# Two additions per tile of a gated MLP move from Pool to VectorE

**Trace summary.** The page is one execution under the profiler, slowest core; times in us unless marked ns, Lnnn a source line. Parts: engine busy times, 40 slices in busy tenths (PEclk is TensorE's granted clock), DMA queues, the critical chain, the costliest instruction groups (busy, mean ns, idle before and its releaser), DMA issues.

```text
span 284.5 us, 4213 instructions
## 1 busy us (share of the span) xinstructions
PE 274.7 (97%) x1333; PEld 226.5 (80%) x1333; DVE 210.1 (74%) x298; ACT 135.6 (48%) x201; POOL 147.8 (52%) x230
## 2 busy tenths in 40 slices
PE   7999999999979999999999999999999999999993
PEld 5676787888868778888888888888888888888881
DVE  2784989799996499969976886867649559655372
ACT  4753243543368736653654554525266345433232
POOL 0144897446320387699767443308699753444200
PEclk9999999999999999999999999999999999999999
DMA  6976823742700022663342433004962321324003
GB/s 172 380 203 192 195 89 106 215 137 67 205 6 0 0 76 82 163 165 89 88 149 96 136 90 116 3 0 108 253 172 97 96 91 37 111 56 168 0 0 147
DMA packets 18815, 32.41 MB, mean 114 GB/s; under 512 B 5354, under 2 KB 7018, under 8 KB 18410
## 3 DMA queue, kind: packets, MB, share of 16 engines
q1 hardware_dynamic: 17898, 30.65, 36.8%
q0 software_dynamic: 896, 1.51, 2.3%
HBM read 29.53 MB, written 4.85 MB: 121 GB/s over the span
## 4 chain that ended last, share of the span: by engine, by line
PE 65%; DVE 14%; ACT 4%; issue 2%; DVEq 0%
PE bank L424 18%; PE bank L425 18%; PE bank L426 18%; PE bank L436 5%; PE bank L443 4%; DVE xc L1076 2%; ACT tgu_stack L821 2%; DVE x_sum L1143 2%; DVE gs L1076 2%; DVE t_raw L1076 1%; DVE x_sum L1145 1%; DVE ws L1076 1%; DVE w_split L1076 1%; DVE t_own L1156 1%; DVE xb L1076 1%
## 5 line engine op out<-in xcount | busy, mean ns | idle before, releaser
L1512 POOL TENSOR_TENSOR s<-s,s 128x512 f32<-128x512 f32 x11 | 19.3, 1759 | 48.0 <-ACT s L925 48.0
L425 PE MATMUL bank<-actv,dns 128*128 128x512 f32 x88 | 34.5, 392 | 0.0
L424 PE MATMUL bank<-actv,dns 128*128 128x512 f32 x88 | 34.5, 392 | 0.0
L426 PE MATMUL bank<-actv,dns 128*128 128x512 f32 x88 | 34.3, 389 | 0.0
L1076 DVE TENSOR_TENSOR dns<-dn_raw,dns 128x512 fp32r<-128x512 f32 x22 | 15.9, 722 | 20.8 <-ACT dns L821 20.7
L1438 POOL TENSOR_TENSOR wraw<-wraw 128x256 f32<-128x256 f32 x33 | 29.0, 894 | 0.9
L821 ACT ACTIVATE dns<-dn_raw 128x512 fp32r<-128x512 f32 x22 | 13.8, 628 | 29.8 <-PE bank L426 22.2
L1076 DVE TENSOR_TENSOR ws<-wraw,ws 128x1792 fp32r<-128x1792 f32 x11 | 23.4, 2126 | 1.1 <-ACT ws L821 1.1
L1076 DVE TENSOR_TENSOR gs<-gs_raw,gs 32x1024 fp32r<-32x1024 f32 x11 | 22.3, 2033 | 0.5 <-ACT gs L821 0.3
L1486 POOL CAST adn<-adn_raw 128x64 fp32r<-128x64 f32 x22 | 8.8, 402 | 25.3 <-PE bank L436 25.3
L821 ACT ACTIVATE ws<-wraw 128x1792 fp32r<-128x1792 f32 x11 | 18.7, 1699 | 1.9 <-PE bank L443 1.9
(11 more groups left out here) (189 smaller groups left out, 758.2 us busy)
## 6 DMA issues: line engine op xcount, KB each, us to landing
wraw<-in_w SPq DMA_DIRECT2D x22, 256.0 KB, 3.1
gs_raw<-b_tiles SPq DMA_DIRECT2D x44, 128.0 KB, 2.8
dn_raw<-in_w SPq DMA_DIRECT2D x22, 256.0 KB, 2.7
x_sum<-in_xt SPq DMA_DIRECT2D x8, 256.0 KB, 6.6
out_t<-x_sum SPq DMA_DIRECT2D x8, 256.0 KB, 2.3
b_tiles<-in_l2b SPq DMA_DIRECT2D x8, 176.0 KB
w_raw<-in_w SPq DMA_DIRECT2D x4, 256.0 KB, 6.4
w_raw<-in_w SPq DMA_DIRECT2D x1, 1024.0 KB, 8.8
```

The costliest lines, as they stand in the source:

```text
L424: nc.tensor.matmul(psum, w_hi_, x_hi_, start=start, stop=False, skip_group_check=True)
L425: nc.tensor.matmul(psum, w_hi_, x_lo_, start=False, stop=False, skip_group_check=True)
L426: return nc.tensor.matmul(psum, w_lo_, x_hi_, start=False, stop=stop, skip_group_check=True)
L1512: nc.gpsimd.tensor_tensor(s5, s5, s7, ALU.add).then_inc(s57_done, 1)
```

**Old kernel.**

| | before |
|---|---|
| time, median of 3 | 285.22 us |
| the profiled execution's own time | 286.43 us |
| its span in the profile | 284.5 us |
| TensorE (PE) busy | 274.7 us, 97% |
| VectorE (DVE) busy | 210.1 us, 74% |
| ScalarE (ACT) busy | 135.6 us, 48% |
| Pool busy | 147.8 us, 52% |
| Pool, first addition (L1512), 11 times | 19.3 us, 1759 ns each |
| Pool, second addition (L1514), 11 times | 17.7 us, 1611 ns each |

**Computes.**

```python
gate = lora_add(einsum('bnh,fh->bnf', x, W_gate), x, A_gate, B_gate)
up   = lora_add(einsum('bnh,fh->bnf', x, W_up),   x, A_up,   B_up)
act  = jax.nn.silu(gate) * up
down = lora_add(einsum('bnf,hf->bnh', act, W_down), act, A_down, B_down)
x = x + down
```

**Patch.** The two additions that make `s5 + s7 + s1` for a tile go from Pool's list to VectorE's. For tiles 0 and 1 they stand after the addition of up's first half (and a split), and from tile 2 on after the split of the adapters' next block and before the gate addition. Pool's list keeps the weight sums of tiles 4 to 10, now without the additions between them.

```diff
@@ VectorE
+            def rest_of(f):
+                ve.wait_ge(s5_kept, f + 1)
+                ve.wait_ge(s7_kept, f + 1)
+                s5, s7 = ((s5_0, s7_0), (s5_1, s7_1))[f == 1]
+                v.tensor_tensor(s5, s5, s7, ALU.add).then_inc(s57_done, 1)
+                ve.wait_ge(s57_done, f + 1)
+                v.tensor_tensor(s5, s5, s1[f % 2], ALU.add).then_inc(rest_done, 1)
...
             up0_of(0)
             split_w(2)
+            rest_of(0)
             up1_of(0)
             u2_of(1)
...
             up0_of(1)
             split_gs(2)
+            rest_of(1)
             up1_of(1)
...
                     split_gs(f + 1)
+                rest_of(f)
                 gate1_of(f)
                 acts_of(f)
@@ Pool
-            def sum_rest(f):
...
-            sum_rest(0)
-            sum_rest(1)
-            for f in range(2, NF):
-                if f + 2 < NF:
-                    sum_w(f + 2)
-                sum_rest(f)
+            for f in range(4, NF):
+                sum_w(f)
```

**Effect.** Run time went up by 0.78%.

The changed kernel takes 288.22 us (median of 20 executions) against 285.90 us (20 executions of the kernel before, timed beside it). The ratio is 1.0078, with a 95% interval of 1.0056 to 1.0100: slower by 2.3 us between the medians. The profiled execution of the changed kernel took 290.0 us, with a span of 288.3 us.

The account below looks back on a forecast made before the run. The prediction took TensorE to set the pace in the gate and up products, with VectorE having time in hand. It added 1.5 us for the late u of tile 1 to 285.2 us: 286.7 us, between 285.0 and 288.4.

Parts of the forecast that it names:

- The largest single loss: Change from tile 0 to tile 1: tile 0's two additions on VectorE delay u and TensorE by about 1.5 us.
- The tiles in the middle: Nine steady tiles: about 1.4 us of moved additions per tile fit VectorE's idle gaps, so no gain or loss.
- the additions of tile 1 still meet their reader in time: Opening of the stage: tile 1's additions come 6 us after tile 0's and were given no loss.
- What the sum left out: The sum, for the whole kernel: 285.2 us plus 1.5 us for the late u gives 286.7 us.
- The strongest way to the other side: Not slower: without Pool's share VectorE's splits and products shorten, hiding the extra work; about 285.0 us, no separate chance given.

**Why the prediction was right, and where it fell short.**

**The main cause: the additions of the first two tiles came into a stretch in which VectorE's queue has no room.** In the kernel before VectorE was busy for 13.74 of the 14 us from 101 to 115 us. The four additions of tiles 0 and 1 added 3.2 us there (0.68, 0.69, 1.12 and 0.69 us in the changed kernel), and TensorE, which waits for later results of the same queue, became late. The kernel took 288.22 us against 285.90 us (ratio 1.0078, 1.0056 to 1.0100). With the additions of tiles 0, 1, 2 and 10 left on Pool and those of tiles 3 to 9 moved it took 286.02 us, a ratio of 1.0003 (0.9980 to 1.0025).

**The largest single loss was named rightly, and its size too.** The prediction said that the two additions of tile 0, queued on VectorE behind a weight split and ahead of u of tile 1 (the sum that TensorE's adapter of tile 1 waits for), make u and with it TensorE 1.5 us late. The trace shows TensorE's wait for u at 1.79 us against 0.29 us before, and its way from `gate1_adapter(0)` to that point at 9.14 us against 7.62 us: 1.52 of the 2.3 us. With tile 0's additions back on Pool the wait was 0.29 us again, and the kernel took 286.97 us, a ratio of 1.0039 (1.0008 to 1.0070) instead of 1.0078. Of the 1.5 us by which 288.22 us lies above the forecast of 286.7 us, 0.7 us is the time of the kernel before, which was 285.90 and not 285.2 us beside the changed one.

**The tiles in the middle neither gain nor lose, as said.** From tile 4 to tile 10 TensorE takes 73.79 us against 73.78 us before. The moved additions went into VectorE's idle time ahead of the gate addition and the one behind it: 1.11 and 0.93 us idle before, 0 and 0.36 us after, in one tile each. The prediction counted tiles 2 and 3 with them, and a part of the opening's loss comes out there.

**The step that fell short: that the additions of tile 1 still meet their reader in time, so that the wait for u is all.** Their reader is the up addition of tile 1, and it started 15.33 us behind `gate1_adapter(0)` instead of 13.06 us. ScalarE's keeping of s5 of tile 2 waits for it, and TensorE for that. With only tile 0's additions back on Pool, TensorE waited 0.22 us there and tiles 2 and 3 took 0.47 us longer than before. When the wait for u was filled with seven more matmuls, tiles 2 and 3 took 0.34 us longer than before. When u was put ahead of the additions, the wait for u went and waits of 0.93 and 0.91 us came in tile 2, both on ScalarE, which in turn waits for VectorE; that kernel took 287.57 us (ratio 1.0061, 1.0031 to 1.0090). The additions of both opening tiles together, 3.2 us on VectorE, were the term to weigh against the room in the queue, and not the two of tile 0 alone.

**What the sum left out: the clock behind the idle time.** In both traces of the changed kernel the granted clock of TensorE fell from 1.00 to 0.50, the 1.2 GHz level, right behind the wait of 1.8 us, and tile 2 took 12.0 us instead of 10.6 us. With the wait filled, the clock stayed at 1.00 there, and tile 2 took 10.76 us. The Trainium skill, page "TensorE: Matmul & The Clock Gate", section "Part 1: The HAM clock gate", says that the clock passes at half or full rate by how busy TensorE has lately been; the traces agree, with 0.50 and 1.00 as the two levels. The half clock does not explain the median, however. Four of 20 timed executions had the mean clock of the traces with the dip, and a median of 289.5 us; the others had a higher mean clock and a median of 288.0 us. The kernel with the wait filled, whose trace has no dip, was no faster than these (288.38 us, beside 286.04 us for the kernel before). In its trace the 0.7 us beyond u are 0.34 us in tiles 2 and 3 and 0.37 us in the first part of the down products. That the 16 executions lost their time in the same places is argued, since no trace of the changed kernel without the dip was taken.

**The strongest way to the other side did not come.** It was that VectorE and Pool stop slowing each other and that this pays for the extra work. VectorE did get shorter work: its busy time rose by only 7.7 us for 22 additions of 16.9 us in all, its weight splits went from 2126 to 2018 ns each and the splits of the adapters' blocks from 2033 to 1520 ns. But the split ahead of u took 2.03 us before and 2.02 us after, so nothing was saved where TensorE first waits. Behind u one product went from 1.79 to 0.69 us, which paid for a part of tile 1's additions only.

**Still open:** the 0.3 to 0.9 us that the first part of the down products took longer in some traces and not in others, also in the kernel with the last tile's additions on Pool as before. Two traces of the changed kernel itself differ there by 0.27 us. No run moves the additions of tile 2 or of tile 10 alone, so that they cost nothing by themselves is not shown.

**What to carry to other kernels.**

An engine with a quarter of its time free in the mean may have none where a stage opens (VectorE was busy for 74% of the span, and for 13.74 of 14 us there): read the queue from the timeline of the first tiles, count everything that moves into that stretch, and look for the first result behind it that the bottleneck waits for. Moving work only in the steady tiles cost nothing here (1.0003), while moving those of the first three tiles and the last one too cost 2.3 us. If, as here, another order only shifts the wait to the next reader of the same queue, it is the work in the stretch that has to go.

**What the runs showed of the hardware that was not expected.**

Additions of 128x512 in float32, with both inputs in SBUF, ran nearly one behind the other on VectorE and Pool. With tile 0's additions alone moved, and tile 1's still on Pool at that time, VectorE's took 1.78 and 1.63 us instead of 0.68 us, Pool's first 2.58 us instead of 1.30 us, TensorE waited 3.85 us, and the kernel took 291.03 us, a ratio of 1.0162 (1.0118 to 1.0206): a part of a change cost twice the whole. The Trainium skill, page "SBUF — State Buffer", section "SBUF: two separate sides", says that these two engines share a pair of ports that one of them holds for a whole instruction while the other stands still, if VectorE's instruction has two inputs in SBUF and Pool's reads there. The trace agrees to within some tenths of a us: VectorE's additions, 0.68 us long alone, ended 0.54 to 0.55 us after the end of Pool's. In the kernel before, beside additions of VectorE with only one input in SBUF and the other in PSUM, Pool's took 1.29 and 1.30 us.

Behind an idle time of TensorE of 1.8 us the granted clock fell to 0.50 in both traces of the change, though by their mean clock most of its timed executions had no such dip. It stayed at 1.00 behind 0.29 us in the trace of the kernel before, and behind two idle times of 0.93 and 0.91 us in tile 2 where u was put ahead of the additions.
